# Expert weights split once and read back, sums turned back a unit later, and 16 products in front of an attention loop

## What was changed

Weights are split once per pair of feed-forwards. In ffn0a ScalarE makes the first parts of four experts and GpSimd the rest of the work; the parts are written to DRAM during units 8 to 15 and read back into WS during the first attention. Those of ffn1 are split by GpSimd into a staging tile during the first attention, written to DRAM, read back at the end of ffn0b and again during the second attention. The sum is turned back one unit later, with transposes alone, and b2 is added when the gates are applied. The early constants are loaded from ScalarE's queue, two of them laid out on the host. Two bursts of eight products of 128 rows by 512 columns stand in front of the first attention's loop.

```diff
-        GT8 = at("GT8", 112, [E, T], F32)
+        STAGE1 = at("STAGE1", 88, [P, 2, 2, 2 * I1 + C1 * D], F32R)
...
+        parts0_dram = nc.dram_tensor("split_experts0", [P, 2, E, F0 + C0 * D], F32, kind="Internal").ap()
+        parts1_dram = nc.dram_tensor("split_experts1", [P, 2, E, 2 * I1 + C1 * D], F32, kind="Internal").ap()
...
+            def write_parts0(e):
+                sp.wait_ge(s["ffn0a"]["ws"], e + 1)
+                sp.dma_start(parts0_dram[:, :, e, :],
+                             WS[:, :, :].rearrange("p i (e n) -> p i e n", e=E)[:, :, e, :].bitcast(F32)).then_inc(s_out0, DMA)
+            def read_parts0(e):
+                if e % 2 == 0:
+                    sp.wait_ge(s["attn0"]["pv"], len(CAUSAL) * (e // 2 + 1))
+                sp.dma_start(WS[:, :, :].rearrange("p i (e n) -> p i e n", e=E)[:, :, e, :].bitcast(F32),
+                             parts0_dram[:, :, e, :]).then_inc(s_w[e], DMA)
...
             gate_rows("ffn0a")
-            spread_gates("ffn0a", 0, NU)
+            for u in range(NU):
+                spread_gates("ffn0a", u, u + 1)
+                if WRITE_AT <= u < WRITE_AT + E:
+                    write_parts0(u - WRITE_AT)
+                if READ_AT <= u < READ_AT + E:
+                    load_expert(1, a["L1_ffn_W1"], a["L1_ffn_W2"], u - READ_AT, s_w1)
...
+            for e in range(E):
+                unstage(e)
+            for e in range(E):
+                read_parts0(e)
...
+            sp.wait_ge(s["ffn0b"]["o"], NU)
...
+            for e in range(E):
+                read_parts1(e)
...
                     for b in range(BPT):
-                        cols, k = slice(b * P, (b + 1) * P), g * BPT + b
-                        if layer == 0:
-                            pe.matmul(PS[:, 2, cols], GT8[:, k * P:(k + 1) * P], B2[:, :], start=True, stop=False)
-                            ins = pe.matmul(PS[:, 2, cols], ACC[g % 2][:, cols], IDN[:, :], start=False, stop=True)
-                        else:
-                            ins = pe.transpose(PS[:, 2, cols], ACC[g % 2][:, cols], IDN[:, :])
+                        cols = slice(b * P, (b + 1) * P)
+                        ins = pe.transpose(PS[:, 2, cols], ACC[g % 2][:, cols], IDN[:, :])
...
-                    if u > E and u % E == 1:
+                    if u > E and u % E == 2:
                         turn_back(u // E - 1)
...
+            def burst(bank, products):
+                for _ in range(products):
+                    pe.matmul(PS[:, bank, :], MASK[:, 0, :], MASK[:, 1, :].unsqueeze(1).broadcast_to([P, BPT, P]),
+                              start=True, stop=True, skip_group_check=True)
...
                             pe.matmul(PS[:, RBANK[u % 3], :], spread[:, u, :], nrm, start=True, stop=True).then_inc(q["rnps"], 1)
+                        if u >= 2 * NQ:
+                            burst(4, BURST // 2)
                         if u >= 2:
                             first_stack(L, u - 2)
...
+            def first_weights(e):
+                act.wait_ge(s_w[e], 2 * DMA)
+                nc.scalar.copy(experts(WS[:, 0, :], *SHAPE[0])[0][:, e, :], experts(W, *SHAPE[0])[0][:, e, :]).then_inc(s_whi, 1)
...
+                if L == "ffn0a":
+                    for e in range(BY_SCALAR - 1):
+                        first_weights(e)
                 act.wait_ge(s_var, STAGE[L])
                 nc.scalar.activation(SD[:, :], VE[:, :], ACT.Sqrt).then_inc(s_sd, 1)
+                if L == "ffn0a":
+                    first_weights(BY_SCALAR - 1)
...
+                def gated(dst, u, e):
+                    y, gates = PS[:, YBANK[e], :], GB[:, u % RING, :]
+                    if layer == 0:
+                        return v.scalar_tensor_tensor(out=dst, in0=y, scalar=B2[:, e:e + 1], in1=gates, op0=ALU.add, op1=ALU.mult)
+                    return v.tensor_tensor(dst, y, gates, ALU.mult)
...
-                    if u % E == 1:
+                    if u % E == 2:
                         finish(u // E - 1)
-                    if u % E == 2 and L != "ffn1b":
+                    if u % E == 3 and L != "ffn1b":
...
+            for e in range(BY_SCALAR):
+                pool.wait_ge(s_whi, e + 1)
+                pool.tensor_tensor(second[:, e, :], raw0[:, e, :], first[:, e, :].bitcast(F32), ALU.subtract).then_inc(s["ffn0a"]["ws"], 1)
...
-            pool.wait_ge(s["attn0"]["pv"], len(CAUSAL) * NHG)
-            split_experts("ffn0b")
-            pool.wait_ge(s["ffn0b"]["o"], NU)
+            pool.wait_ge(s["attn0"]["ye"], len(LATER))
             pool.wait_ge(s_w1, 2 * E * DMA)
-            split_experts("ffn1a")
+            for e in range(E):
+                if e >= 2:
+                    pool.wait_ge(s_unstage[e % 2], DMA * (e // 2))
+                pool.tensor_copy(STAGE1[:, e % 2, 0, :], raw1[:, e, :]).then_inc(s_wlink, 1)
...
-            split_experts("ffn1b")
```

More of the change, by code:

```diff
@@ L123, in macaron @@
         GTT = sb("GTT", [P, P])
-        B2 = sb("B2", [E, P])
+        B2 = sb("B2", [P, E])
         PM = sb("PM", [P, HG * BPT, NQ])
@@ L132, in macaron @@
         gate_dram = nc.dram_tensor("gate_rows", [4, E, T], F32, kind="Internal").ap()
+        parts0_dram = nc.dram_tensor("split_experts0", [P, 2, E, F0 + C0 * D], F32, kind="Internal").ap()
+        parts1_dram = nc.dram_tensor("split_experts1", [P, 2, E, 2 * I1 + C1 * D], F32, kind="Internal").ap()
         max_dram = nc.dram_tensor("max_rows", [H, MPARTS, T], F32, kind="Internal").ap()
         def experts(buf, width, chunks):
-            n = E * width
-            return (buf[:, 0:n].rearrange("p (e f) -> p e f", e=E),
-                    buf[:, n:n + E * chunks * D].rearrange("p (e c d) -> p e c d", e=E, c=chunks))
+            both = buf[:, 0:E * (width + chunks * D)].rearrange("p (e n) -> p e n", e=E)
+            return both, both[:, :, 0:width], both[:, :, width:].rearrange("p e (c d) -> p e c d", c=chunks)
         SHAPE = ((F0, C0), (2 * I1, C1))
@@ L159, in macaron @@
             if L.startswith("ffn"):
-                names += ["hps", "raw", "hi", "hid", "xs", "ws", "o", "yd", "acc", "ob", "bdone"]
+                names += ["hps", "raw", "hi", "hid", "xs", "o", "yd", "acc", "ob", "bdone"]
                 names += ["up"] if L.startswith("ffn1") else []
+                names += ["ws"] if L == "ffn0a" else []
             else:
@@ L178, in macaron @@
         s_gtps, s_gcopy, s_gw = sem("turned_gates"), sem("turned_gates_copied"), sem("gate_rows_out")
-        s_g8 = sem("gate_rows_in")
         s_gb = [sem(f"gates_spread_{i}") for i in range(RING)]
@@ L182, in macaron @@
         s_x = sem("x_in")
-        s_w0 = [sem(f"w_ffn0_{i}") for i in range(E // 2)]
+        s_w = [sem(f"expert_{i}_in") for i in range(E)]
         s_w1 = sem("w_ffn1")
+        s_whi = sem("first_parts_by_scalar")
+        s_out0 = sem("split_experts0_out")
+        s_stage = sem("expert1_staged")
+        s_unstage = [sem(f"expert1_unstaged_{i}") for i in range(2)]
         s_spread = sem("head_spread")
@@ L199, in macaron @@
         GATES_AT = 3
-        WEIGHTS_AT = 12
+        WRITE_AT, READ_AT = 8, 16
+        BY_SCALAR = 4
+        HALF_STACK = T * 4 // 1024
         XBANK = {"attn0": 6, "attn1": 0}
@@ L217, in macaron @@
         LATER_AT = [(i, sum(1 for at in TURN_AT if at <= i)) for i in range(2, len(CAUSAL) - 1) if i not in TURN_AT][:len(LATER)]
+        LOADED = {"ffn0b": 3 * DMA, "ffn1a": 4 * DMA, "ffn1b": 5 * DMA}
         NEARLY, NCONST = 8, 13
@@ L225, in _ @@
             sp.dma_start(X[:, :, :], a["L0_attn_x"].rearrange("o (b p) d -> p (o b) d", p=P)).then_inc(s_x, DMA)
[L227 to L232, removed]
             consts = [
@@ L241, in _ @@
                            (BO[i][:, :], a[f"bo{i}"].partition_broadcast(P))]
[L242 to L247, removed]
-                for e in range(E):
-                    sp.dma_start(wa[:, e, :], w1v[:, e, :]).then_inc(done[e * len(done) // E], DMA)
-                    sp.dma_start(wb[:, e, :, :], w2v[:, e, :, :]).then_inc(done[e * len(done) // E], DMA)
@@ L252, in _, with load_expert @@
[L252 to L255, removed]
+            assert len(consts) == NCONST
+            def load_expert(layer, w1, w2, e, done):
+                _, wa, wb = experts(W, *SHAPE[layer])
+                sp.dma_start(wa[:, e, :], w1.rearrange("e d f -> d e f")[:, e, :]).then_inc(done, DMA)
+                sp.dma_start(wb[:, e, :, :], w2.rearrange("e (c p) d -> p e c d", p=P)[:, e, :, :]).then_inc(done, DMA)
@@ L256, in _ @@
+            with nc.allow_non_contiguous_dma(reason="small constants"):
+                for e in range(E):
+                    load_expert(0, a["L0_ffn_w1"], a["L0_ffn_w2"], e, s_w[e])
                 for dst, src in consts:
                     sp.dma_start(dst, src).then_inc(s_const, DMA)
+            def write_parts0(e):
+                sp.wait_ge(s["ffn0a"]["ws"], e + 1)
+                sp.dma_start(parts0_dram[:, :, e, :],
```

(115 more changed lines are left out.)

## What the kernel has to compute

```python
x = x + 0.5 * _L0_ffn_ref(_layernorm(x), ...)     # ffn0a
x = x + _L0_attn_ref(_layernorm(x), ...)          # attn0, causal, 16 heads of 8
x = x + 0.5 * _L0_ffn_ref(_layernorm(x), ...)     # ffn0b, the same weights as ffn0a
x = x + 0.5 * _L1_ffn_ref(_layernorm(x), ...)     # ffn1a
x = x + _L1_attn_ref(_layernorm(x), ...)          # attn1
x = x + 0.5 * _L1_ffn_ref(_layernorm(x), ...)     # ffn1b, the same weights as ffn1a

# _L0_ffn_ref: top 2 of 8 experts, all experts computed densely
h = jax.nn.gelu(jnp.einsum('bsd,edh->bseh', x, w1) + b1, approximate=False)   # 128 -> 512
expert_out = jnp.einsum('bseh,ehd->bsed', h, w2) + b2                         # 512 -> 128
sel = jnp.take_along_axis(expert_out, top_i[..., None], axis=2)
return (top_p[..., None] * sel).sum(axis=2)
# _L1_ffn_ref: silu(x @ W1[e][:, :256]) * (x @ W1[e][:, 256:]) @ W2[e], gates alike, no bias
```

## Where the time went without the edit

| what | value |
|---|---|
| median of 3 runs | 1969.68 us (1967.65 to 1973.36) |
| the profiled execution: time, span | 1975.86 us, 1974.0 us |
| busy in the span: TensorE, VectorE, ScalarE, GpSimd | 1814.7, 1348.4, 1351.2, 117.9 us |
| mean granted TensorE clock | 0.93 |
| first turn back of ffn0a (L401, L402) | from 98.50 to 102.00 us |
| first turning of XN in ffn0b, ffn1a, ffn1b (L345) | 640.16, 876.86, 1805.19 us |
| gate rows written in ffn0a, ffn0b, ffn1a, ffn1b | 63.66, 680.76, 912.79, 1841.16 us |

### One profiled run, no edit

One profiled execution on the slowest core, in us unless ns is written; L12 is line 12 of the kernel. 1 busy time (PEld: TensorE's weight loads), 2 busy tenths in 40 slices (PEclk: granted clock), 3 DMA queues, 4 the chain that ended last, 5 costly groups with the idle time before them and its releaser, 6 DMA issues.

```text
span 1974.0 us, 31351 instructions
## 1 busy us (share of the span) xinstructions
PE 1814.7 (92%) x11940; PEld 1046.2 (53%) x11940; DVE 1348.4 (68%) x2440; ACT 1351.2 (68%) x1802; POOL 117.9 (6%) x137
## 2 busy tenths in 40 slices
PE   5899979999998899987996999999999999997798
PEld 4678733333333677766783544444444444435686
DVE  6766652200002766667997899999999999934788
ACT  4777635888987677754553387887788778785454
POOL 5100000000001500022000000000000000003100
PEclk9999985999998799979997599999999999998999
DMA  5311000000000141102210000000000000000222
GB/s 133 67 43 38 27 11 1 1 1 1 1 1 1 27 121 43 38 11 55 65 54 0 1 2 2 2 2 2 2 2 2 2 3 2 2 2 1 69 62 64
DMA packets 39314, 47.57 MB, mean 24 GB/s; under 512 B 8569, under 2 KB 19969, under 8 KB 39169
## 3 DMA queue, kind: packets, MB, share of 16 engines
q1 hardware_dynamic: 39184, 45.74, 8.4%
HBM read 44.15 MB, written 1.57 MB: 23 GB/s over the span
## 4 chain that ended last, share of the span: by engine, by line
PE 46%; DVE 27%; issue 15%; ACT 9%; DMA 1%; DVEq 1%; SPq 0%; ACTq 0%
DVE PM L1144 15%; PE PS L367 10%; PE PS L380 8%; PE PS L522 7%; PE PS L509 7%; ACT XN L758 3%; DVE HS L949 3%; ACT HS L749 2%; PE PS L607 2%; PE PS L531 2%; PE PS L423 2%; PE PS L513 1%; PE PS L345 1%; DVE OS L972 1%; ACT SCR L820 1%
## 5 line engine op out<-in xcount | busy, mean ns | idle before, releaser
L1144 DVE TENSOR_REDUCE PM<-PS 128x1 f32<-128x512 f32 x1024 | 619.8, 679 | 16.4 <-PE PS L607 11.2
L820 ACT ACTIVATE SCR<-PS 128x1024 f32<-128x1024 f32 x512 | 522.8, 1024 | 140.2 <-PE PS L509 139.8
L509 PE MATMUL PS<-STK,STK 32*128 32x512 f32 (+1 forms) x1664 | 397.2, 490 | 6.7 <-ACT SCR L811 3.8
L367 PE MATMUL PS<-XS,WS 128*128 128x512 f32 x1536 | 386.4, 402 | 8.3 <-DVE XN L945 5.1
L607 PE MATMUL PS<-STK,STK 32*128 32x512 f32 x1024 | 382.9, 515 | 9.2 <-DVE PM L1144 4.0
L367 PEld LDWEIGHTS PS<-XS,WS 128*128 128x128 f32 x1536 | 298.6, 195 | 76.2 <-DVE XN L945 7.6
L531 PE MATMUL PS<-SCR,VA 128*32 128x256 f32 (+1 forms) x4096 | 327.1, 391 | 12.4 <-DVE OS L1096 9.6
L949 DVE TENSOR_TENSOR HS<-XN,HS 128x512 fp32r<-128x512 f32 x384 | 268.2, 716 | 95.7 <-ACT HS L749 90.5
L380 PE MATMUL PS<-HS,WS 128*128 128x512 f32 x1152 | 303.6, 410 | 30.2 <-DVE HS L949 22.5
L509 PEld LDWEIGHTS PS<-STK,STK 32*128 32x128 f32 x1664 | 156.2, 186 | 324.2 <-issue 194.9
L749 ACT CAST HS<-XN 128x512 fp32r<-128x512 f32 x384 | 231.2, 622 | 109.1 <-DVE XN L945 108.8
(11 more groups left out here) (127 smaller groups left out, 1030.1 us busy)
## 6 DMA issues: line engine op xcount, KB each, us to landing
GB<-gate_rows SPq DMA_DIRECT2D x128, 256.0 KB, 3.2
W<-in_L_ffn_w SPq DMA_DIRECT2D x16, 256.0 KB, 5.8
W<-in_L_ffn_W SPq DMA_DIRECT2D x8, 256.0 KB, 4.4
W<-in_L_ffn_W SPq DMA_DIRECT2D x8, 128.0 KB, 4.7
out<-X SPq DMA_DIRECT2D x4, 256.0 KB, 3.7
WA<-in_wa SPq DMA_DIRECT2D x2, 256.0 KB, 4.0
XN<-in_headspread SPq DMA_DIRECT2D x1, 512.0 KB, 3.1
STK<-max_rows SPq DMA_DIRECT2D x32, 8.0 KB
```

What stands on the lines that cost most here:

```text
L367: ins = pe.matmul(PS[:, 4 + c, :], wa[x][:, e, c * P:(c + 1) * P], XS[:, y, g * QT:(g + 1) * QT], start=(i == 0), stop=(i == 2))
L509: ins = pe.matmul(PS[:, bank + i, 0:width], STK[1][rows(j), hg, kb * P:(kb + 1) * P], STK[0][rows(j), hg, q0:q0 + width], start=True, stop ...
L820: nc.scalar.activation(prob[:, k % 2, 2 * part:2 * part + 2, :], PS[:, 2 * part:2 * part + 2, :], ACT.Exp, scale=SCALE1).then_inc(q["ex"], 1)
L1144: v.tensor_reduce(PM[:, (k % HG) * BPT + quarter, i:i + 1], PS[:, 5 + turn[1] % 3, :], AX_X, ALU.max).then_inc(q["mused"], 1)
```

## A guess before measuring

The prediction took no single bound: different things end the waits, so it summed by stage. Savings of 41 + 6 (turns), 30 (starts) and 8 (first attention) made 85 us, giving 1885 us, range 1855 to 1918.

## On the chip

New time over old: 0.9604, so faster.

The changed kernel took 1892.55 us (median of 4 executions, 1886.36 to 1900.08) against 1971.52 us before: a ratio of 0.9604, 95% interval 0.9557 to 0.9651. In the profiled executions the span went from 1974.0 to 1885.5 us.

What follows compares the result with a forecast made beforehand.

Steps and rivals of the forecast that it cites:

- the term for the turning back: Feed-forward passes: turning the sum one unit later with four transposes saves 41 us in ffn0 and 6 us in ffn1.
- the starts: Starts of the feed-forwards: three of four weight splits leave the path; 7 us each and 2 for loads, 30 us.
- the first attention: Loop's start: 16 products in front gain net 13 us if the clock holds, at seven in ten; 8 us counted.
- the 6 that were assumed: Six inner turns in the two ffn0 passes: 6 us back of each 8.
- the wait for VectorE's last add: At a turn in ffn0: it waits for VectorE's last add before its products; no separate size given.
- the length of eight full-precision products: At a turn in ffn0: eight full-precision products run after the wait; no separate size given.
- the slow products behind them: Behind a turn in ffn0: twelve products take 4.20 us instead of 2.72.
- the loads moved to another queue: Starts of the feed-forwards: small loads move to another queue, 2 us.
- the 9 us for ffn0a: Start of ffn0a: 7 us as for each start, plus 2 us for the moved loads.
- a loss of 3 if not: First attention: the 16 products lose 3 us if the clock does not hold; holding was put at seven in ten.
- about 3 were put: First attention's 16 products: about 3 us at full clock, from 5.65 us for the second attention's at half clock.
- The strongest way to slower: 8 MB written in ffn0a delay gate rows, read-back holds later starts: 60 us, about 1997 us; slower at 0.02.

## Review

### Why the prediction was right, and where it missed

The range (1855 to 1918 us) held the 1892.55, with 79 us saved where 85 were forecast. That the sum came out so near is in part luck: the term for the turning back was too small, those for the starts and, on the average, for the first attention too large.

**The main cause of the gain is the turning back, as forecast, and it was undersized.** The sum of each group of 512 tokens is turned back one unit later now, in ffn0 by four transposes in place of eight full-precision products. The forecast gave it 47 us: 41 in the two ffn0 passes, 6 in the ffn1 passes. With the turns alone changed in the kernel before, the time fell from 1969.55 to 1918.80 us, by 51 us; between the two profiles, which lie a little further apart, 47.7 us came from the ffn0 passes and 8.3 from the ffn1 passes, 56 in all. A turn between two groups of a ffn0 pass gave the 7.5 us that a group's 51.5 us stood above the 44.0 now, not the 6 that were assumed. The forecast named three parts, the wait for VectorE's last add, the length of eight full-precision products, and the slow products behind them, without sharing the cost among them. With four transposes at the old place ffn0 lost 9.4 us to the changed kernel; with the eight products at the new place it lost 27. So in ffn0 the products are the larger part. They can also bring down the clock: at the new place, where nothing waits ahead of them, the granted clock behind the first turn was 0.60 and twelve products took 4.33 us instead of 2.75; with the transposes at the old place the clock stayed at 1.00. The two costs together are more than their sum (47.7 against 36 us), and most of the difference is the clock. Before, all six turns between groups met the half clock (0.50), and the turns with the twelve products behind each took 52.1 us; with the eight products at the new place three of six did, and the same work took 41.2 us, 10.9 less. In the ffn1 passes, which turned with transposes before as well, the old place alone cost 7.3 us.

**The starts were oversized.** The forecast took 7 us for each start and 2 for the loads moved to another queue, 30 us. The changed kernel, compared with the one that has the turns alone, gained 0.7 us in ffn0a, 12.3 in ffn0b, 4.7 in ffn1a and 4.5 in ffn1b, 22 us. The last three come to 21.5 us where 21 were forecast, but singly one was too small and two too large. The step that failed is the 9 us for ffn0a: there the splitting wasn't taken off the path but moved to the units right behind the gates, in longer instructions. With GpSimd's splitting of the last four experts left out of ffn0a (it used the first four's weights twice) that pass ended 9.4 us earlier, and VectorE's subtractions behind the gates took 688 ns instead of 1440. With the loads moved, VectorE aggregated the first statistics 3.1 us earlier (11.72 instead of 14.79 us), but none of it was left. ScalarE waited for three experts' weights ahead of its square root, which began at 16.31 us as before (16.28). Then two short VectorE instructions beside GpSimd's subtractions took 4.3 us together instead of 1.25, and the first turning of XN began at 23.10 instead of 20.78 us.

**The first attention was judged by the wrong alternatives.** The forecast weighed 13 us of gain if the 16 products in front of the loop hold the clock at full against a loss of 3 if not. No profile shows the clock held: it falls at the loop's start with the products and without them. What varies is how soon it comes back. The same kernel took 1886 to 1888 us in three executions and 1897 to 1901 in five; the profiles of either group show a low clock of 24 and of 55 us, and a first attention of 372.87 and 386.14 us, with the other stages alike. Without the products it took 383.48 us, and four executions lay within 2.4 us. So executions with the products took 10.6 us less or 2.7 more than that, by these counts about 2 us less on the average (3/8 of 10.6 less 5/8 of 2.7), where 8 were forecast. The medians with and without them, 1892.55 (1898.10 when repeated) and 1897.32 us, don't tell them apart. That the products bring the early return is likely, not shown: of 21 executions of the four kernels that have them, 10 belong to the early group of their kernel by time and mean clock, and of eight executions of two kernels without them none does. By this count they would give some 4 us (10/21 of 10.6 less 11/21 of 2.7), an estimate. They took 3.66 us themselves at granted clock 1.00, where about 3 were put: the 5.65 us of the second attention's products, which the forecast halved, had run only in part at half clock (granted clock 0.76 from 1130 to 1135 us). Why the clock comes back early in some executions wasn't found: up to the fall, the chains of waits of both profiles hold the same pieces in the same order.

**The feared cost didn't come.** The strongest way to slower was that 8 MB written during ffn0a delay the gate rows. Between 100 and 125 us the DMA engines moved 230 GB/s and TensorE was busy throughout; from 100 to 190 us VectorE waited for no transfer, and groups stayed at 44.0 us. Nor did the parts read back hold up a later pass: all three became shorter.

### What to carry to other kernels

Look at what runs in the few microseconds between two steady stretches: short full-precision products cost their own length and can also slow what comes behind them, and a wait of one engine's order for another's last result can often be put one unit later for nothing. Work that moves from one start to another place is not gone: ask which engine it slows there, and how long its single instructions are. And where one kernel's times fall into two groups, profile one execution of each before a median is read as the effect of an edit.

### What the runs showed of the hardware

The granted clock of the first attention's loop, which uses 32 rows of the array, stays at half for 24 or for 55 us in executions of one and the same kernel, while TensorE is recorded busy for 5.00 of every 5 us after the first 5; 16 products of 128 rows right before it don't prevent the fall. The Trainium skill's page "TensorE: Matmul & The Clock Gate", section "What's actually happening", says that half clock is the default and that activity lifts it. The two levels agree with these traces, 0.50 and 1.00; what ended the low stretch early in one execution and late in another, no run here shows.

Two small VectorE instructions of 128x16 took 2.01 and 2.26 us beside GpSimd's subtractions of 128x1024 (2.34 us each on average), 0.71 and 0.52 us beside the subtractions of 128x512 and casts of the kernel before (1.3 and 0.6 us there), and 0.17 us elsewhere. So what these two took went with the length of the neighbour's instruction; no run changed that length alone.
